# An attention and quantised FFN layer on eight cores: paired layer norm, softmax sums spread on chip, mask as a matmul, x and bias added last

## The diff under test

Layer norm works on two row tiles at a time, with four buffers where it had two or three; V's product of a pair is emitted two pairs later, all its evictions are on ScalarE, and two weight units are pumped in each pair. The softmax sums go from SBUF to SBUF, on the SyncE queue as all of `norm`'s transfers, with six staging slots in place of three and longer delays. The causal mask is a matmul (identity times a matrix of 0 and -30000) added to the scores in PSUM, in place of a multiplication of the exponentials. The output projection copies its two halves out by ScalarE and VectorE and adds nothing; x and the bias are added on GpSimd in the down stage. Buffers are laid out anew: the attention output takes the place of the V of head pairs that are done.

```diff
-    tri = (np.arange(128)[:, None] <= np.arange(128)[None, :]).astype(BFNP)
-    return eb, np.concatenate([tri, tri], axis=1)
+    k, q = np.arange(128)[:, None], np.arange(128)[None, :]
+    tri = np.concatenate([(k == q).astype(np.float32), np.where(q < k, -30000.0, 0.0)], axis=1)
+    return eb, tri.astype(BFNP)
...
# layernorm_v: the loop (stats, normalise, quantise now take a pair, the small steps on 128x2)
-        for t in range(NT + 1):
-            if t < NT:
-                stats(t)
-            if t >= 1:
-                quantise(t - 1)
-            if t < NT:
-                normalise(t)
-            if t >= 1:
-                v_unit(t - 1)
-                if t % 4 == 0:
-                    for _ in self.project(0, [t // 4 - 1], (4, 5, 6, 7)):
+        B.mean_bank = lambda: 4
+        n = NT // 2
+        for p in range(n + 2):
+            if p < n:
+                stats(p)
+            if 1 <= p <= n:
+                quantise(p - 1)
+            if p < n:
+                normalise(p)
+            if p >= 2:
+                v_unit(2 * p - 4)
+                v_unit(2 * p - 3)
+                if p % 2 == 1:
+                    for _ in self.project(0, [(p - 3) // 2], (4, 5, 6, 7)):
                         pass
+            if p < n:
+                self.pump(2)
...
# v_unit: the evictions
-                if half == 0:
-                    g = B.op("scalar", lambda e, o=dst, i=src: e.copy(out=o, in_=i), [g])
-                else:
-                    g = B.op("vector", lambda e, o=dst, i=src: e.tensor_copy(out=o, in_=i), [g])
+                dst = vp[:, 4 * half:4 * half + 4, t, :, 0:64]
+                g = B.op("scalar", lambda e, o=dst, i=src: e.copy(out=o, in_=i), [g])
...
# attention, norm (RING = 6)
-            def out_sums():
-                tok["a"] = B.dma("gpsimd", B.s_sum[row, 0:1, :], sa[64:65, :], f"NA{s3}", [ga])
-                tok["b"] = B.dma("gpsimd", B.s_sum[row, 1:2, :], sb[63:64, :], f"NB{s3}", [gb])
-            def in_sums():
-                tok["c"] = B.dma("gpsimd", B.rs[s3][:], B.s_sum[row].rearrange("a (p f) -> (a p) f", f=8),
-                                 f"NC{s3}", [tok["a"], tok["b"]] + rs_free[s3])
+            def spread():
+                tok["a"] = B.dma("sync", rs[0:64, :],
+                                 sa[64:65, :].rearrange("a (p f) -> a p f", f=8), f"NA{s6}", [ga])
+                tok["b"] = B.dma("sync", rs[64:128, :],
+                                 sb[63:64, :].rearrange("a (p f) -> a p f", f=8), f"NB{s6}", [gb])
...
-            for d, fn in ((0, out_sums), (2, in_sums), (5, invert), (5, out_rec), (7, in_rec), (10, scale)):
+            for d, fn in ((0, spread), (7, invert), (7, out_rec), (10, in_rec), (13, scale)):
                 later(d, fn)
...
# attention, a step: the mask
+                for loc in range(2):
+                    if sts[loc] is not None and sts[loc]["diag"]:
+                        qk_g[loc] = B.mm(B.P[SB[s2][loc]][:, 0:128], B.tri[:, 0:128], B.tri[:, 128:256], False, True,
+                                         [B.tri_in], inc=True)
...
-                if sa and sb and sa["diag"]:
-                    m = k0 - 512 * j
-                    p2 = B.pt[s3][:].rearrange("p (l q) -> p l q", l=2)[:, :, m:m + 128]
-                    g = B.op("vector", lambda e, p=p2: e.tensor_tensor(
-                        out=p, in0=p, in1=B.tri[:].rearrange("p (l q) -> p l q", l=2), op=ALU.mult),
-                        ready[0] + ready[1] + [B.tri_in])
...
                 if hp < 7:
                     seen += 1
-                    n = 97 * seen // n_bg - done_bg
-                    self.pump(n)
-                    done_bg += n
+                    self.pump(self.pumped_before + (97 - self.pumped_before) * seen // n_bg - self.pumped)
                 else:
-                    self.pump(1 if si % 2 else 0)
+                    self.pump(1 if si % 4 else 0)
...
# out_projection, a tile
-            gx = B.op("gpsimd", lambda e: e.tensor_tensor(out=B.xo[par][:], in0=B.xo[par][:], in1=B.bo_bc[:],
-                                                          op=ALU.add), [x_in[t], bo_in])
...
-                g = B.op("vector", lambda e, b=b, hh=half: e.tensor_tensor(
-                    out=B.ao[par][:, 512 * hh:512 * hh + 512], in0=B.P[b][:],
-                    in1=B.xo[par][:, 512 * hh:512 * hh + 512], op=ALU.add), [g, gx] + ao_free[par])
...
+                if half == 0:
+                    g0 = B.op("scalar", lambda e, b=b: e.copy(out=ao[:, 0:512], in_=B.P[b][:]), [g] + ao_free[t % 4])
+                    B.bg[b] = [g0]
+                else:
+                    g1 = B.op("vector", lambda e, b=b: e.tensor_copy(out=ao[:, 512:1024], in_=B.P[b][:]),
+                              [g] + ao_free[t % 4])
+                    B.bg[b] = [g1]
...
# down, a tile
+            x_in = B.dma("sync", B.xo[par][:], xv[t], f"XO{par}", xo_free[par])
             a_in = B.dma("sync", B.la[par][:], av[t], f"LA{par}", la_free[par] + [B.acc_out[t]])
+            gx = B.op("gpsimd", lambda e: e.tensor_tensor(out=B.xo[par][:], in0=B.xo[par][:], in1=B.bo_bc[:],
+                                                          op=ALU.add), [x_in, bo_in])
+            gx = B.op("gpsimd", lambda e: e.tensor_tensor(out=B.la[par][:], in0=B.la[par][:], in1=B.xo[par][:],
+                                                          op=ALU.add), [a_in, gx])
+            xo_free[par] = [gx]
```

More of the change, by code:

```diff
@@ L27 @@
 VW = 132
+HW = NT * VW
+RING = 6
 def _head_steps(h):
@@ L119, in places @@
         self.am = small("am", NT, F32)
-        self.lnst = small("lnst", 2 * 24, F32)
+        self.lnst = small("lnst", 2 * 48, F32)
         self.bqk_sb = small("bqk_sb", 16, F32)
@@ L127, in places @@
         self.hst = small("hst", 16, F32)
-        self.rs = [small(f"rs{i}", 8, F32) for i in range(3)]
-        self.rr = [small(f"rr{i}", 8, F32) for i in range(3)]
+        self.rs = [small(f"rs{i}", 8, F32) for i in range(RING)]
+        self.rr = [small(f"rr{i}", 8, F32) for i in range(RING)]
         a_xn = o
-        a_v = a_xn + 32768
-        a_wqk = a_v + NT * 8 * VW * 2
+        a_va = a_xn + 32768
+        a_wqk = a_va + 9 * HW * 2
         a_qk0 = a_wqk + 8192
@@ L135, in places @@
         a_psr = a_qk1 + 8192
-        a_ws = a_psr + 22528
+        a_ws = a_psr + 51200
         a_tmp = a_ws + 24576
-        a_afm = a_tmp + 4096
-        a_gate = a_afm + 32768
+        a_gate = a_tmp + 4096
         assert a_gate + 32768 <= 229344, a_gate + 32768
@@ L142, in places @@
         self.xn_fm = at("xn_fm", ND * 2048, BF16, a_xn)
[L143 removed]
+        self.va = at("va", 9 * HW, BF16, a_va)
         self.wqk_sb = [at(f"wqk_sb{i}", 2048, BF16, a_wqk + 4096 * i) for i in range(2)]
@@ L147, in places @@
         self.pt = [at(f"pt{i}", 1024, BF16, a_psr + 2048 * i) for i in range(3)]
-        self.stg = [[at(f"stg{l}_{i}", 512, F32, a_psr + 6144 + 6144 * l + 2048 * i) for i in range(3)] for l in range(2)]
-        self.rb = [at(f"rb{i}", 512, F32, a_psr + 18432 + 2048 * i) for i in range(2)]
+        self.rb = [at(f"rb{i}", 512, F32, a_psr + 6144 + 2048 * i) for i in range(2)]
+        self.stg = [[at(f"stg{l}_{i}", 512, F32, a_psr + 10240 + 2048 * RING * l + 2048 * i)
+                     for i in range(RING)] for l in range(2)]
@@ L150, in places @@
         self.ws = [at(f"ws{i}", 2048, F32, a_ws + 8192 * i) for i in range(3)]
         self.tmp = [at(f"tmp{i}", 1024, BF16, a_tmp + 2048 * i) for i in range(2)]
-        self.afm = at("afm", ND * 2048, BF16, a_afm)
         self.wq = {"g": at("wq_g", 32768, FP8, a_gate), "u": at("wq_u", 32768, FP8, a_xn),
[L154 to L162, removed]
+                   "d": at("wq_d", 32768, FP8, a_va)}
+        self.xt = [at(f"xt{i}", 1024, F32, a_psr + 4096 * i) for i in range(4)]
@@ L163, in places @@
+        self.xn = [at(f"xn{i}", 1024, F32, a_psr + 16384 + 4096 * i) for i in range(4)]
+        self.yq = [at(f"yq{i}", 1024, F32, a_psr + 32768 + 4096 * i) for i in range(2)]
+        self.nb = [at(f"nb{i}", 1024, BF16, a_psr + 40960 + 2048 * i) for i in range(2)]
+        self.xb = [at(f"xb{i}", 1024, BF16, a_psr + 45056 + 2048 * i) for i in range(3)]
         self.wv_sb = at("wv_sb", ND * 1024, BF16, a_gate)
+        self.bv_f = at("bv_f", 1024, F32, a_gate + 16384)
+        self.bv_row = at("bv_row", 1024, BF16, a_gate + 20480)
@@ L164, in places @@
         self.wo_sb = at("wo_sb", ND * 1024, BF16, a_wqk)
[L165 to L168, removed]
+        self.ao = [at(f"ao{i}", 1024, F32, a_psr + 34816 + 4096 * i) for i in range(4)]
+        self.h = [at(f"h{i}", 4096, F32, a_psr + 16384 * i) for i in range(2)]
@@ L169, in places @@
         self.nt = [at(f"nt{i}", 1024, BF16, a_qk1 + 2048 * i) for i in range(3)]
         self.n2b = [at(f"n2b{i}", 2048, BF16, a_wqk + 4096 * i) for i in range(2)]
[L171 to L174, removed]
+        a_n2 = a_psr + 32768
@@ new lines, in places @@
```

(127 more changed lines are left out.)

49 lines of the change are left out of this document (15 added, 34 removed).

## The program it belongs to

```python
xn = _layernorm(x)                        # no scale, no shift
# attention: 16 heads of 64, causal, ALiBi bias slope_h * (k - q)
q, k, v = split(xn @ w_in + b_in)
attn = softmax(q @ k.T / 8 + alibi_causal_bias)
a = (attn @ v) @ w_out + b_out
# feed forward, ternary weights and 8-bit activations, inner size 4096
gate = silu(_bitlinear(xn, w_gate)); up = _bitlinear(xn, w_up)
f = _bitlinear(gate * up, w_down)
x = x + a + f
# _bitlinear: activations round(x * 127 / absmax(row)), weights
# clip(round(w / mean|w|), -1, 1), both scaled back
```

## Where the time went without the edit

| | |
|---|---|
| time, median of 3 | 1460.59 us (1460.54 to 1463.18) |
| profiled execution, its time / span of its slowest core | 1460.73 us / 1459.2 us |
| busy: PE, DVE, ACT, POOL | 1188.3, 816.5, 407.4, 326.8 us |
| mean granted TensorE clock of that core | 0.903 |
| 1,024 gate matmuls of 512 columns, busy | 225.8 us |
| masks on DVE (L626), 128 of them, busy | 45.2 us |
| sums of absolute weights on DVE (L424), 96 of them, busy | 114.7 us |
| DMA moved | 207.48 MB, mean 142 GB/s |

### Profiler output for the unedited kernel

The page is one execution under the profiler, slowest core; times in us unless marked ns, Lnnn a source line. Parts: engine busy times, 40 slices in busy tenths (PEclk is TensorE's granted clock), DMA queues, the critical chain, the costliest instruction groups (busy, mean ns, idle before and its releaser), DMA issues.

```text
span 1459.2 us, 13287 instructions; the slowest of 8 cores (1449.2 to 1459.2 us)
## 1 busy us (share of the span) xinstructions
PE 1188.3 (81%) x5138; PEld 472.6 (32%) x5138; DVE 816.5 (56%) x1143; ACT 407.4 (28%) x717; POOL 326.8 (22%) x401
## 2 busy tenths in 40 slices
PE   0667777768786877365677999999999999999996
PEld 0222222222221222012223444444444444444442
DVE  2554456656555878472965777887885565101110
ACT  1323344455574766360001122122122111000000
POOL 1222225544434343333343000000000000000000
PEclk9887888888897897577889999999999999999998
DMA  9344436454455435544898343344311704698221
GB/s 184 86 116 98 145 91 189 124 181 139 144 181 160 160 131 195 152 160 131 268 316 307 123 130 123 111 136 129 98 69 66 150 30 113 162 172 217 87 69 47
DMA packets 140369, 207.48 MB, mean 142 GB/s; under 512 B 108561, under 2 KB 108817, under 8 KB 127890
## 3 DMA queue, kind: packets, MB, share of 16 engines
q1 hardware_dynamic: 120770, 151.70, 36.2%
q0 software_dynamic: 19536, 54.94, 13.0%
HBM read 151.81 MB, written 38.01 MB: 130 GB/s over the span
## 4 chain that ended last, share of the span: by engine, by line
PE 51%; DMA 24%; DVE 11%; POOL 6%; issue 5%; ACT 2%; SPq 0%; DVEq 0%; POOLq 0%; ACTq 0%
PE pb L222 51%; DMA s_sum<-stg 6%; DMA rs<-s_sum 5%; DMA rb<-s_rec 4%; DMA xo<-x 3%; DMA xn_fm<-xb 3%; DVE wq_u L433 2%; DMA s_rec<-rr 2%; DVE tmp L430 1%; ACT pt L618 1%; POOL afm L537 1%; POOL s_sum L233 1%; POOL afm L534 1%; POOL xo L671 1%; DVE ao L680 1%
## 5 line engine op out<-in xcount | busy, mean ns | idle before, releaser
L618 ACT ACTIVATE pt<-pb,eb 128x512 bf16<-128x512 f32 (+3 forms) x522 | 266.4, 594 | 209.4 <-PE pb L222 203.3
L222 PE MATMUL pb<-pt,v_sb 128*65 128x512 bf16 (+5 forms) x502 | 155.5, 394 | 119.6 <-DVE stg L501 57.7
L222 PE MATMUL pb<-wq_g,nt 128*128 128x512 fp8e4 x1024 | 225.8, 381 | 9.0 <-DVE ao L680 9.0
L222 PE MATMUL pb<-wq_u,nt 128*128 128x512 fp8e4 x1024 | 223.6, 379 | 0.2 <-ACT h L731 0.2
L222 PE MATMUL pb<-wq_d,n2t 128*128 128x512 fp8e4 x1024 | 221.2, 379 | 0.0
L731 ACT ACTIVATE h<-pb,dqg 128x512 f32<-128x512 f32 x128 | 87.2, 689 | 349.0 <-PE pb L222 331.5
L222 PE MATMUL pb<-xn_fm,wqk_sb 128*128 128x512 bf16 x512 | 167.5, 423 | 0.0
L741 DVE SCALAR_TENSOR_TENSOR h<-pb,dqu,h 128x512 f32<-128x512 f32 x128 | 95.9, 749 | 113.6 <-PE pb L222 112.2
L222 PEld LDWEIGHTS pb<-wq_g,nt 128*128 128x128 bf16 x1024 | 100.4, 98 | 131.8 <-DVE ao L680 7.5
L222 PE MATMUL pb<-wv_sb,xn_fm 128*128 128x512 bf16 x256 | 75.4, 448 | 80.5 <-DMA xn_fm<-xb 80.5
L222 PEld LDWEIGHTS pb<-wq_u,nt 128*128 128x128 bf16 x1024 | 100.0, 98 | 121.4 <-ACT h L731 0.7
(11 more groups left out here) (77 smaller groups left out, 921.8 us busy)
## 6 DMA issues: line engine op xcount, KB each, us to landing
ws<-wg SPq DMA_DIRECT2D x32, 1024.0 KB, 5.6
ws<-wu SPq DMA_DIRECT2D x32, 1024.0 KB, 6.2
ws<-wd SPq DMA_DIRECT2D x32, 1024.0 KB, 5.8
s_n<-n2b POOLq DMA_DIRECT2D x32, 512.0 KB, 3.8
xt<-x SPq DMA_DIRECT2D x16, 512.0 KB, 4.5
rb<-s_rec POOLq DMA_DIRECT2D x64, 128.0 KB, 4.6
xo<-x SPq DMA_DIRECT2D x16, 512.0 KB, 8.3
s_acc<-ao POOLq DMA_DIRECT2D x16, 512.0 KB, 8.3
```

The lines of the kernel that those rows point to most:

```text
L222: self.run("tensor", lambda e: e.matmul(out, lhsT, rhs, start=start, stop=stop, skip_group_check=loose, tile_position=pos), after, (self.s ...
L618: g = B.op("scalar", lambda e, d=dst, s=src, c=col: e.activation(out=d, in_=s, func=AF.Exp, bias=B.eb[:, c:c + 1]), [qk_g[loc], B.eb_in] + ...
```

## A guess before measuring

TensorE never pauses from 800 to 1240 us, so gains must come before: layer norm 38, attention 65 and output projection 35 sum to 138 us from 1460.6, giving 1322 us, range 1280 to 1375 us.

## Measured

Change in run time: -11.9%.

The changed kernel takes 1287.17 us in the median (1286.81 to 1288.79, 4 runs), against 1460.84 us for the kernel before on the same chip. The ratio is 0.881, with a 95% interval of 0.8795 to 0.8826: 173.7 us less.

A forecast was written before the change was run, and what follows sets the result against it.

The forecast's parts named there:

- The upper bound: Slow end of the forecast range, 1375 us, said to stand for half the attention gain lost.
- Attention: 65 us forecast: Attention: six staging slots and one DMA hop less take most staging waits, the mask wait goes; 65 of 116 us net.
- let exponentials and weight units bind next: Attention: once staging and mask waits shrink, exponentials and weight units limit the stage, so only 65 us are counted.
- the clock: A higher granted clock, together with all waits gone, was the fast end of the range, 1280 us.
- the cost of the mask matmuls: Attention: 256 matmuls of 128 columns, each a quarter of a 0.22 us one, cost 14 us, nearer 20 at the granted clock.
- Layer norm: 38 us forecast: Layer norm stage: about 13 us a pair instead of some 20, gaining 38 us.
- start-up: Layer norm stage: 12 us of start-up latency were expected to stay.
- the weight loads to cost DMA bandwidth: Layer norm stage: DMA already busy 0.43 and eight weight loads of 1 MB added, limiting the gain.
- Output projection: 35 us forecast: Output projection: half the evictions on ScalarE, x gone, 1.5 MB a tile at 4.5 us; 35 of 48 us gained.
- x and the bias would be added for nothing in the down stage: Down stage: the x load and two GpSimd adds a tile hide behind 13.6 us of matmuls.
- Of gate and up the forecast said that TensorE never pauses: From 800 us to 1240 us TensorE never pauses and its work is unchanged, so no gain there.
- The way to slower: Softmax transfers block on SyncE's queue, staging waits double to some 150 us, layer norm gains nothing: 1475 us; slower 0.04.

## Review

### Why the prediction was right, and where a term was off

The forecast was 1322 us with a range of 1280 to 1375 us, 95% for faster. The kernel took 1287.2 us, 173.7 us less than before and inside the range, 35 us below the likeliest value. Direction and stages were right; two of the three terms were mis-sized. Luck had a part in it: attention gained 51 us more than forecast and the layer norm 15 us less. Had the layer norm given its 38 us too, the time would have been some 1272 us, below the range. The upper bound does not follow from the terms either: with half of the attention gain lost they give 1355 us and not 1375 us.

**Main cause: VectorE no longer stands in front of a reciprocal whose data has not landed.** In the kernel before, VectorE waited 124.7 us during attention at the reciprocal of the softmax sums, which travelled from SBUF to DRAM and then back to SBUF on the GpSimd queue. VectorE executes in order, so the reciprocal held back the PSUM copies that TensorE needed. In the changed kernel that wait is 15.2 us. With the old path of the sums put back alone, it was 157.7 us and the kernel lost 110 us (ratio to the kernel before 0.956 instead of 0.881). Attention gained 115.9 us between its first matmul and that of the output projection.

(Waits and clock are those of attention on the slowest core. The lengths of the two stages are medians of the eight cores of one profiled execution. Lost us are the difference of the ratios to the kernel before, times 1460.8, for the whole kernel.)

| what the changed kernel had put back | VectorE's wait at the reciprocal, us | TensorE's wait for staging copies, us | clock | attention, us | output projection, us | lost, us |
|---|---|---|---|---|---|---|
| nothing | 15.2 | 38.3 | 0.94 | 362.4 | 74.8 | 0 |
| the mask on VectorE | 19.7 | 24.7 | 0.87 | 387.4 | 63.2 | 13 |
| three slots, old delays | 45.1 | 49.9 | 0.92 | 384.7 | 73.5 | 15 |
| the route through DRAM on GpSimd | 86.1 | 69.0 | 0.88 | 416.1 | 76.8 | 54 |
| route, slots and delays | 157.7 | 101.8 | 0.84 | 469.5 | 78.9 | 110 |
| all of these and the mask | 121.8 | 70.6 | 0.82 | 483.8 | 65.2 | 111 |
| (the kernel before) | 124.7 | 79.7 | 0.81 | 475.4 | 111.6 | 174 |

What stays open is which half of the route costs more, the hop through DRAM or the GpSimd queue, and how slots and delays share their part. The times of the rows with 15, 54 and 110 us come from two runs each.

**Attention: 65 us forecast, 115.9 us measured; this is the term that failed.** The prediction read the waits for the staging copies as a matter of slots and of one transfer less, counted 65 of 116 us, and let exponentials and weight units bind next. It had looked at what TensorE waited for and not at what VectorE itself waited for. The exponentials did not bind: ScalarE is busy 266.8 of 363 us and TensorE waits 0.7 us for them. The weight units do in part. TensorE's longest pause in the changed kernel's attention, 11.87 us, ends with a staging copy that stood behind four weight units and a weight tile that had not landed (VectorE, then TensorE):

```profile
473.51 0.75 DVE L447 TENSOR_SCALAR tmp<-ws,wmean 128x1024 bf16<-128x1024 f32 x1 [3.50 <-DMA ws<-wu]
...
479.53 0.68 DVE L521 COPY stg<-pb 65x512 f32<-65x512 f32 x1
...
480.26 1.21 PE L226 MATMUL pb<-pt,va 128*65 128x512 bf16 x2 [11.87 <-DVE stg L521]
```

The other miss is the clock, which the forecast had only at the edge of its range. The stage's granted clock rose from 0.81 to 0.94 as the pauses went, and TensorE's busy time fell by 31.7 us with 256 matmuls more. TensorE's idle time fell by 84.3 us, and the two together are the 116.

**The mask.** Its VectorE waits of 39.7 us did go, as forecast, but the cost of the mask matmuls was underestimated: 256 of them are busy for 36.8 us, not 14 to 20 us, or 0.14 us each where 0.055 us, a quarter of a 512-column one, had been taken. They overlap other matmuls in the records, so that is an upper bound. With the mask alone back on VectorE, attention was 25.0 us longer and the kernel 13 us, since the output projection behind it was 11.6 us shorter. With the old path of the sums too, the mask cost 14.3 us in attention and next to nothing in the kernel (ratios 0.957 and 0.956). So a TensorE wait of 39.7 us, exchanged for the matmuls, was worth 25 us in its stage, less beside the longer wait, and a third of it in the kernel's time.

**Layer norm: 38 us forecast, 22.7 us measured.** The forecast's sum does not come out: 7 us on each of eight pairs are 56 us, and 44 with 12 us of start-up kept. It was the start-up that stayed whole, the first matmul at 34.4 us and before at 33.4 us. Behind it, to the first score matmul, a pair took 18.3 us before and takes 15.3 us now, where some 20 and 13 us had been put. The prediction expected the weight loads to cost DMA bandwidth. What the trace shows is a cost by VectorE's order: it waited 25.25 us at the sum of a weight tile that had not landed, ahead of the statistics of the second pair. Without weight units in this stage a pair took 13.0 us, the first score matmul came 18.9 us sooner, and attention, which then had all the units, was only 6 us longer. That kernel took 0.869 of the time before, 18 us better than the change as made. How much of it is bandwidth was not measured apart.

**Output projection: 35 us forecast, 36.7 us measured.** DMA had been busy 0.99 at 334 GB/s and 2 MB a tile; the change leaves 1.5 MB, for which the forecast was 4.5 us a tile. The stage takes 77.0 us for 16 tiles, 4.8 us each, and DMA is busy 0.93 of the stage. The count of 1.5 MB is not exact: 21.3 MB moved in the stage, 1.33 MB a tile, and with the mask on VectorE 17.5 MB in 65 us, since the number of weight loads that fall into the stage varies. The changed kernel in the middle of that stage:

```profile
560.00:580.00 20.00, 15.11 (x69) 6.19 (x68) 12.95 (x14) 2.34 (x4) 2.13 (x4) 1.00 0.98 324
```

That x and the bias would be added for nothing in the down stage also held. VectorE waits 123.4 us for the GpSimd additions there, TensorE not at all, and the stage is 233.8 us against 233.6 us. (Of gate and up the forecast said that TensorE never pauses; it pauses once, for 2.3 us, which changes nothing.)

**The way to slower did not happen.** The fear was that transfers of the sums on SyncE would be stuck between weight loads and transposes. A 2 KB transfer does take a median of 4.9 us to land there, and 15.0 us at worst, against 3.3 and 3.2 us for the two that followed each other in the old path. But the reciprocal comes seven steps behind the one transfer, some 10 us by an estimate from attention's 363 us and about 250 steps, and it waited in 8 cases of 31 only. The 2 MB load stays on the other queue.

### What to carry to other kernels

When TensorE waits for VectorE, ask next what VectorE was waiting for: an in-order engine that stands at an instruction whose DMA has not landed holds up all that is emitted behind it, and the trace puts the wait down to instructions that are not the cause. Emit the consumer of a transfer later than its usual landing, issue no small urgent transfer right behind a load of megabytes, and put no first use of a large load into an engine's stream while the load is still in flight. Waits on one engine do not add up: what one is worth depends on which others are left. Read a part's worth in its own stage as well as in the kernel's time, for here the stage behind gave back half of what the mask cost.

### What the runs showed of the hardware that was not expected

A 2 KB transfer issued right behind a 2 MB load on the same GpSimd queue made the next one wait 19.92 us (17.65 us in the changed kernel with the route of the sums put back). The load itself needed 20.5 us to land (18.1 us in that run).

SyncE was not the quicker issuer for small transfers: sums from SBUF to SBUF took a median of 4.9 us to land, those from SBUF to DRAM on GpSimd 3.3 us, and 4 KB of reciprocals, the same transfer on either queue, went from 1.7 us on GpSimd to 4.6 us on SyncE. The issues of the kernel before and of the changed one (size, median us to landing):

```profile
s_rec<-rr POOLq DMA_DIRECT2D x31, 4.0 KB, 1.7
...
s_rec<-rr SPq DMA_DIRECT2D x31, 4.0 KB, 4.6
```

The broadcasts of 128 KB show no such loss, 4.8 us on GpSimd and 4.3 us on SyncE. The Trainium skill, DMA: Bandwidth & Descriptors, Specifications, gives a first byte after about 0.6 us for the path of SyncE and 1 us for that of GpSimd. The measured landings, which include the queueing, run the other way here.
